# When indirect transfers may start beside a mixture-of-experts pair loop: three release points a pair in place of two

**Profiler page.** One profiled execution on the slowest core, in us unless ns is written; L12 is line 12 of the kernel. 1 busy time (PEld: TensorE's weight loads), 2 busy tenths in 40 slices (PEclk: granted clock), 3 DMA queues, 4 the chain that ended last, 5 costly groups with the idle time before them and its releaser, 6 DMA issues.

```text
span 432.7 us, 10554 instructions
## 1 busy us (share of the span) xinstructions
PE 320.8 (74%) x3287; PEld 262.6 (61%) x3287; DVE 315.2 (73%) x996; ACT 264.8 (61%) x486; POOL 267.1 (62%) x278
## 2 busy tenths in 40 slices
PE   0257288785848989886999999989989989995210
PEld 0254156553537868875889888777777778883100
DVE  4988979878772747676744366899899988676646
ACT  0772087964654656772878787777778767763100
POOL 2003337777877777774780047777777777777573
PEclk9999569998987999998999999999999999997555
DMA  6999459995465686874996879999999999987653
GB/s 224 324 333 356 167 151 358 352 369 191 163 193 196 197 256 205 255 252 143 283 305 207 257 233 342 353 311 356 338 320 347 349 281 296 331 265 233 193 150 109
DMA packets 93511, 114.04 MB, mean 264 GB/s; under 512 B 9873, under 2 KB 82834, under 8 KB 93458
## 3 DMA queue, kind: packets, MB, share of 16 engines
q1 hardware_dynamic: 79488, 79.19, 56.8%
q0 software_dynamic: 12288, 33.57, 23.8%
q10 hardware_dynamic: 1682, 0.59, 0.5%
HBM read 57.48 MB, written 55.84 MB: 262 GB/s over the span
## 4 chain that ended last, share of the span: by engine, by line
PE 33%; DVE 21%; issue 9%; ACT 3%; DMA 3%; POOL 3%; ACTq 1%; SPq 1%; POOLq 0%; DVEq 0%
PE bank L854 15%; PE bank L876 7%; DVE xn_parts L1580 5%; PE bank L660 4%; PE bank L867 3%; DVE sh_silu L1543 3%; POOL xn_parts L642 3%; DVE sh_h L1535 2%; DVE xn_f L1529 2%; PE bank L952 2%; DVE mix_sb L1557 1%; ACT xn_f L1864 1%; DMA x_ring<-h_states 1%; DMA y_slots<-y_ring 1%; PE bank L902 1%
## 5 line engine op out<-in xcount | busy, mean ns | idle before, releaser
L623 POOL DMA_INDIRECT x_slots<-xn_parts,slot_u x128 | 129.7, 1013 | 90.2 <-DVE slot_u L1258 35.1
L642 POOL DMA_INDIRECT xn_parts<-y_slots,slot_u x128 | 130.9, 1022 | 68.4 <-issue 59.4
L854 PE MATMUL bank<-w_all,xn_f 128*128 (+1 forms) x936 | 119.3, 278 | 8.5 <-ACT xn_f L1856 6.3
L854 PEld LDWEIGHTS bank<-w_all,xn_f 128*128 128x128 f16 x936 | 90.2, 101 | 23.6 <-issue 12.6
L1856 ACT ACTIVATE xn_f<-bank 128x1024 f16<-128x1024 f16 x78 | 79.3, 1018 | 0.9 <-PE bank L660 0.9
L1529 DVE SCALAR_TENSOR_TENSOR xn_f<-bank,xn_f 128x256 f32<-128x256 f32 x78 | 32.9, 422 | 63.3 <-ACT xn_f L1864 59.9
L876 PE MATMUL bank<-w_all,sh_silu 128*128 (+1 forms) x468 | 66.4, 279 | 1.9 <-ACT y_ring L1880 1.9
L1880 ACT ACTIVATE y_ring<-bank 128x512 f32<-128x512 f32 x78 | 46.6, 597 | 31.8 <-PE bank L876 29.5
L1864 ACT ACTIVATE xn_f<-bank 128x256 f32<-128x256 f32 x78 | 29.6, 380 | 35.8 <-PE bank L854 35.8
L660 PE MATMUL bank<-ident_h,w_stage 128*128 128x128 f16 x624 | 48.5, 221 | 0.8 <-DMA w_stage<-x_slots 0.8
L876 PEld LDWEIGHTS bank<-w_all,sh_silu 128*128 128x128 f16 x468 | 42.4, 99 | 7.9 <-issue 2.5
(11 more groups left out here) (216 smaller groups left out, 456.7 us busy)
## 6 DMA issues: line engine op xcount, KB each, us to landing
w_stage<-x_slots SPq DMA_DIRECT2D x78, 256.0 KB, 4.8
y_slots<-y_ring SPq DMA_DIRECT2D x78, 256.0 KB, 4.0
x_slots<-zero_h SPq DMA_DIRECT2D x11, 1024.0 KB, 9.4
x_ring<-in_x SPq DMA_DIRECT2D x32, 256.0 KB, 5.5
w_stage<-in_w13t SPq DMA_DIRECT2D x17, 256.0 KB, 3.4
x_ring<-in_x SPq DMA_DIRECT2D x8, 512.0 KB, 7.3
out<-mix_sb SPq DMA_DIRECT2D x15, 256.0 KB
w_stage<-in_w2t SPq DMA_DIRECT2D x17, 128.0 KB, 4.4
```

The costliest lines, as they stand in the source:

```text
L623: eng.indirect_dma_start(out=x_slots, out_offset=bass.IndirectOffsetOnAxis(ap=slot_u[:, n * TOPK + k:n * TOPK + k + 1], axis=0), in_=xn_pa ...
L642: eng.indirect_dma_start(out=fin_y[:, r, j, k, :], out_offset=None, in_=y_slots[0:2 * READY_PAIR[c] * P, :], in_offset=bass.IndirectOffset ...
L854: mm = eng.matmul(gu[:, j * 2 * F:(j + 1) * 2 * F], xg_T[:, n % 2, ((j * 2 + px) * KD + k) * P:((j * 2 + px) * KD + k + 1) * P], weights_o ...
```

**Old kernel.**

| what | value |
|---|---|
| time, median of 3 | 434.62 us (434.02 to 435.09) |
| profiled execution, its own time | 434.43 us |
| profiled execution, span | 432.7 us |
| granted TensorE clock, mean | 0.910 |
| busy: TensorE / VectorE / ScalarE / GpSimd | 74% / 73% / 61% / 62% |
| scatters (L623) | 128, 129.7 us busy, 1013 ns each |
| gathers (L642) | 128, 130.9 us busy, 1022 ns each |
| first and last scatter start | 38.8 and 222.7 us |
| first and last gather start | 253.7 and 425.1 us |

**Computes.**

```python
xn = _layernorm(x)                       # x: (2, 2048, 256)
# recurrence on layernorm(xn)
h  = tanh(h @ A.T + u_t)                 # u = xn2 @ (Ws + Wi).T + bs + bi, 16 states
s  = (H @ Wo.T + bo) * sigmoid(xn2 @ Wg.T + bg) + xn
# mixture of experts
scores = sigmoid(xt @ gate_w.T)
_, idx = top_k(scores + gate_b, 4)
w = 2.5 * scores[idx] / sum(scores[idx])
y = sum_k w_k * (silu(x @ w1_k.T) * (x @ w3_k.T)) @ w2_k.T     # plus the shared expert
out = x + s * silu(y)
```

**Change tried.** Both schedules change. A step is now a third of a pair, with waits at three places: the pair's transposition, the first product of the pair two back, the second product of the pair five back. Scatters are released 1.25 for each head step (was 1.4) and 0.84 for each third (was 1.4 for each half); gathers 0.9 for each third (was 1.3 for each half). The first step numbers change with the unit: 8 thirds (was 5 halves) and 110 thirds (was 74 halves). `head_step`, `slot_x` and `gather_y` stay as they are.

```diff
-    PER_HEAD_STEP, PER_HALF_SCATTER, PER_HALF_GATHER = 1.4, 1.4, 1.3
+    PER_HEAD_STEP, PER_STEP_SCATTER, PER_STEP_GATHER = 1.25, 0.84, 0.9
     HEAD_FREE = 3
     HEAD_SCATTERS = HEAD_FREE + int(HEAD_FIRST[NB] * PER_HEAD_STEP)
-    SCATTER_HALF, GATHER_HALF = 5, 74
+    SCATTER_STEP, GATHER_STEP = 8, 110
...
-            def half_pair(h):
-
-                if h % 2:
-                    eng.wait_ge(pair_gu, h // 2 - 1)
-                else:
-                    eng.wait_ge(pair_t, h // 2)
+            def pair_step(q):
+
+                n, part = q // 3, q % 3
+                if part == 0:
+                    eng.wait_ge(pair_t, n)
+                elif part == 1:
+                    eng.wait_ge(pair_gu, n - 1)
+                elif n > 4:
+                    eng.wait_ge(pair_down, n - 4)
 
             def beside_scatter(i):
 
                 if HEAD_FREE <= i < HEAD_SCATTERS:
                     head_step(int((i - HEAD_FREE) / PER_HEAD_STEP))
                 elif i >= HEAD_SCATTERS:
-                    half_pair(SCATTER_HALF + int((i - HEAD_SCATTERS) / PER_HALF_SCATTER))
+                    pair_step(SCATTER_STEP + int((i - HEAD_SCATTERS) / PER_STEP_SCATTER))
 
             def beside_gather(i):
 
-                h = GATHER_HALF + int(i / PER_HALF_GATHER)
-                if h <= 2 * NPAIR:
-                    half_pair(h)
+                q = GATHER_STEP + int(i / PER_STEP_GATHER)
+                if q < 3 * NPAIR:
+                    pair_step(q)
```

**Forecast.** TensorE was taken as the bottleneck, wanting pair 32 at 237.03 us with data at 248: an 11 us stall. 434.6 + 11 = 445.6, give or take clock and pair speed; predicted 445.5 us, range 438 to 449.

**Effect.** The kernel now needs 2.0% more time.

| | before | after |
|---|---|---|
| median, us | 434.57 (434.02 to 436.15, 10 runs) | 443.11 (441.15 to 445.13, 9 runs) |
| ratio, 95% interval | | 1.0196 (1.0173 to 1.0219) |
| profiled execution, its own time and span | 434.43 and 432.7 | 443.77 and 442.0 |
| mean granted TensorE clock | 0.910 | 0.905 |
| last scatter starts | 222.68 | 238.08 |

A forecast was written before the change was run, and what follows sets the result against it.

The forecast's parts named there:

- Releases and GpSimd's pace: In the pairs, releases slow from 2.8 to 2.52 per pair; GpSimd can't catch up, so scatter 127 goes at about 237 us.
- scatter 110: Scatter released by the end of pair 22's first product, at 214.57 us; the 17 behind it take 21.75 us.
- The head: In the head, releases slow from 1.4 to 1.25 scatters per step, mostly covered by the wait for the routing's last weights.
- The two transfers on the chain: Before pair 32, scatter 127's landing takes 6.2 us and the load of pair 32 another 4.8: data at 248.
- The clock: After TensorE's stall for pair 32, a possibly slower clock, given no size and left outside the sum.
- The sum: Whole kernel: 434.6 us plus a stall of 11 us for pair 32 on the chain gives 445.6.
- The gathers: After pair 31's output, gathers shift along; their release, 2.7 per pair in place of 2.6, changes little.
- The other side: Thinner scatters bring pairs 3 to 20 earlier, swallowing the whole stall and more: 432 us; faster by over 0.3% had 0.06.

**Why the prediction was right, and where its terms were off.**

**The main cause.** The time went from 434.57 to 443.11 us (ratio 1.0196, 1.0173 to 1.0219) because the last of the 128 scatters starts at 238.08 us in place of 222.68, and the load of pair 32, which needs all scatters of its phase, comes too late: TensorE, the bottleneck there, waits 6.9 us for it and then does one pair's step at half clock. With the same three release places and 1.1 scatters for each third of a pair in place of 0.84 the kernel took 434.39 us, the last scatter started at 223.67, and nothing of the loss was left. At 0.80 TensorE's wait was 10.7 us and the time 445.20.

**Releases and GpSimd's pace: right, with one scatter misread.** The prediction said that the change adds no work and moves releases, that 2.52 scatters a pair in place of 2.8 make the last ones late, and that GpSimd can't catch up, since its own pace is slower than the releases. The trace shows that pace: one scatter in about 1.27 us, and so about two in a pair of 2.63 us. It put the last scatter at about 237 us; it was 238.08. It let scatter 110 go at its new release, 214.57 us, and added 0.7 us for earlier scatters without working them out. In the trace no release holds scatter 110: it goes at 216.36, behind a backlog that is older. One long TensorE step ends near 200 us in every kernel here, and what isn't issued by then goes at GpSimd's pace: 18 scatters before, 30 after. Before, the last 17 took 21.75 us, 1.28 each, and twelve more at that pace are 15.4 us, as much as the measured 238.08 - 222.68 = 15.40. That it fits so closely is in part luck: the hold ends 1.22 us sooner (199.71 in place of 200.93), and a hold of 1.07 us at scatter 103 and a slightly slower pace make up for it. Counting from scatter 110 cost little here, but with 0.88 for each third the same way of counting gave 233.5 us where 237.02 came.

**The head: right in the sum, too light in words.** The prediction said that the slower head would mostly be covered. Scatter 47, the one that pair 0 waits for, starts at 115.00 in place of 113.80 us, and the load of pair 0 at 118.18 in place of 118.22. But the head also hands over to the pair schedule at scatter 55 and not 61, and that is six scatters less at 200 us. With the head's 1.4 put back alone the kernel took 434.84 us (ratio 1.0027, 0.9995 to 1.0059): the last scatter started at 230.92, pair 32 was there in time, and TensorE waited 0.4 us for pair 33. So the slower pair pace alone loses nothing that can be measured. The slower head alone, with the old pair pace, wasn't run. By the schedule scatter 104 would be the one held near 200 us, the same as with the head's 1.4 put back, so an estimate from that run is no measurable loss either: each part takes away six of the twelve scatters. The time in hand explains it. SyncE issued the load of pair 32 at 230.36, 6.67 us before TensorE wanted it. In the kernel after, the load starts 240.68 - 238.08 = 2.60 us behind the last scatter and TensorE another 243.50 - 240.68 = 2.82 us behind the load. By these two the last scatter may start at 237.03 - 2.60 - 2.82 = 231.6 us (an estimate) before TensorE waits, 8.9 us later than it did. Six scatters stay within that; twelve don't.

**The two transfers on the chain: mis-sized.** The prediction took the landing of the last scatter as 6.2 us and the load of pair 32 as 4.8, the medians of the profile before. They took 2.39 and 2.78 us. That is 5.8 us too much, and with the last scatter one microsecond later than forecast the data came at 243.5 us in place of 248. All the landing times behind the 6.2 us are of scatters issued between 70 and 93 us, where the core moved 354 GB/s. A likely reason for the short ones is that little else was under way: SyncE had issued nothing since 229.7 us, and the core moved 131 and 24 GB/s in the two windows around that landing, against a mean of 258. That is read from the windows and was not tried by itself; the same landing took 2.39 to 2.40 us in all four kernels where TensorE waited 5 us or more. TensorE needn't stand for it: with the head's 1.4 put back it worked on, SyncE stood, and the load of pair 32 started 233.59 - 230.92 = 2.67 us behind the last scatter.

**The clock: named, not priced.** The prediction left "a slower clock after the stall" outside its sum. During the wait the granted clock fell from 1.00 to 0.50, that is from 2.4 to 1.2 GHz, and the step after it took 5.30 us in place of 2.63: 2.67 us. The Trainium skill, "TensorE: Matmul & The Clock Gate", section "Part 1: The HAM clock gate", says that the array's clock drops to 1.2 GHz when the engine has been idle. The trace agrees: 0.50 was granted from 242 us on, after TensorE had stood since 237. A wait of 5.0 us, with 0.88 scatters for each third, was followed by a step of 4.94 us, one of 10.7 us, with 0.80, by one of 5.30, and one of 0.4 us, with the head's 1.4, left 1.00 granted throughout.

**The sum.** Step 30 starts at 243.50 in place of 237.03: 6.47 us. The slow step adds 2.67, together 9.14. By the first product of step 33 the shift is 254.85 - 246.39 = 8.46, since the kernel before waited 0.6 us there for the state rows and this one doesn't. The last store is issued 9.10 us later (408.06, 398.96); what adds 0.6 us in between wasn't followed, and executions of one kernel differ by more. From that store to the end both take the same, 33.7 and 33.9 us, so nothing is given back. The forecast shift of 11 us was thus 5.8 too much for the transfers, 2.7 too little for the clock and one too little for the last scatter, and errors that partly cancel brought 445.5 near 443.11: the mechanism was right, the closeness of the number is in part luck.

**The gathers: right.** The prediction said that their new release changes little, since GpSimd is busy at its own pace and the last 16 wait for the last outputs. With the gathers' release changed alone the kernel took 434.01 us (ratio 1.0005, 0.9972 to 1.0038). They start 7.5 us later after the change (261.19, 253.70), as they wait for pair 31.

**The other side: it did not come.** The strongest case against was that thinner scatters let the pairs before 200 us run faster. TensorE was only 0.4 us ahead when it came to pair 32 (236.63 in place of 237.03).

**Three places or two: at most a small part.** With half pairs again, but at the new pace and start, the kernel took 441.06 us (ratio 1.0167, 1.0096 to 1.0237), and the last scatter started at 235.45, 2.6 us sooner than with thirds. How much is released by a given time decides; where in a pair it is released moved two scatters across the long step.

**What to carry to other kernels.**

Where one engine paces another's transfers, count what is still to be issued at the last long hold, multiply by the issuing engine's own pace, and compare with the time at which the consumer's load must start. A release rate above that pace doesn't help afterwards, and two small slowdowns can each hide in the time in hand and together exceed it. Before a median of landing times is put into a sum, look at which stretch it stems from: here it came from a busier one. Price a transfer that everything waits for as one that runs alone, and add the step at half clock that followed each TensorE wait of 5 us or more here.

**What the runs showed of the hardware.**

- A TensorE wait of 5.0 us already brought the granted clock to 0.50 and cost 4.94 - 2.63 = 2.31 us in the next step, and one of 5.2 us cost 4.71 - 2.63 = 2.08, against 2.67 us behind a wait of 6.9 or 10.7. The price of the clock grew far less than the wait.
- A scatter's landing took 4.8 to 6.9 us for scatters issued between 70 and 93 us, with 354 GB/s moved, yet 2.39 us when the core was waiting for it. The Trainium skill, "Perfetto Trace Analysis", section "Summary: the profiler window per engine type", says that the span shown for a DMA issued by GpSimd is the writing of its descriptors and leaves out the movement of the data. The trace agrees: GpSimd is busy 0.96 us with the last scatter, and its landing comes 2.39 us after its start.
